# The second product of routed experts in three one-pass matmuls, with its weight slice split for each tile, and 71 tiles for 72

## What was changed

The number of tiles falls by one. `gatedT` and the slice of `w3` that a tile needs are each split into a high part, made by a ScalarE copy to float32r, and a low part, made by a VectorE subtraction; the slice is split anew for every tile into two alternating buffers. `out` issues three matmuls for each of its four chunks. The Silu result goes into `gated` itself, where the gate overwrites it. ScalarE and VectorE read four expert numbers every four tiles, as TensorE did and still does.

```diff
-TILES = 2 * T // P + E
+TILES = 2 * T // P + E - 1
...
-        act_h = s.sb("act_h", [P, 2, H0])
         gated = s.sb("gated", [P, 2, H0])
-        gatedT = s.sb("gatedT", [P, 2, H0])
+        gatedT = [s.sb(f"gatedT{i}", [P, 2, H0], F32R) for i in range(2)]
+        w3_now = [s.sb(f"w3_now{i}", [P, 2, H0 // P * D], F32R) for i in range(2)]
...
+        def load_experts(engine, t, lag, experts):
+
+            first = (t.round + (t.slot + lag) // 4) * 4 + (PAD - lag)
+            _, experts[:] = nc.values_load_multi_w_load_instructions(
+                k.plan[0:1, 1, bass.ds(first, 4)], engines=[engine], min_val=0, max_val=E - 1)
...
             def out(t):
                 i = t.slot % 2
-                expert = experts[(t.slot + OUT) % 4]
-                pe.wait_ge(q.g_copied, t.count)
+                pe.wait_ge(q.g_lo, t.count)
+                pe.wait_ge(q.w3_lo, t.count)
                 if t.after(2):
                     pe.wait_ge(q.y_ready, t.before(2))
                 for c in range(H0 // P):
-                    mm = pe.matmul(y_ps[:, i, 0:D], gatedT[:, i, c * P:(c + 1) * P],
-                                   w3[:, bass.ds(expert * (H0 // P * D) + c * D, D)],
-                                   start=(c == 0), stop=(c == H0 // P - 1))
+                    mm = three_passes(pe, y_ps[:, i, 0:D], [part[:, i, c * P:(c + 1) * P] for part in gatedT],
+                                      [part[:, i, c * D:(c + 1) * D] for part in w3_now],
+                                      start=(c == 0), stop=(c == H0 // P - 1))
                 mm.then_inc(q.y_done, 1)
...
-                    act.wait_ge(q.gated_ready, t.before(2))
-                act.activation(act_h[:, i, :], h1_ps[:, i, :], ACT.Silu).then_inc(q.act_ready, 1)
-
-            def copy_gated(t):
+                    act.wait_ge(q.g_turned, t.before(2))
+                act.activation(gated[:, i, :], h1_ps[:, i, :], ACT.Silu).then_inc(q.act_ready, 1)
+
+            def g_hi(t):
                 i = t.slot % 2
                 act.wait_ge(q.g_turned, t.count)
                 if t.after(2):
                     act.wait_ge(q.y_done, t.before(2))
-                act.activation(gatedT[:, i, :], g_ps[:, :], ACT.Copy).then_inc(q.g_copied, 1)
+                act.activation(gatedT[0][:, i, :], g_ps[:, :], ACT.Copy).then_inc(q.g_hi, 1)
+
+            experts = []
+
+            def w3_hi(t):
+                if t.after(2):
+                    act.wait_ge(q.y_done, t.before(2))
+                act.activation(w3_now[0][:, t.slot % 2, :],
+                               w3[:, bass.ds(experts[(t.slot + 8) % 4] * W3, W3)], ACT.Copy
+                               ).then_inc(q.w3_hi, 1)
+
+            def body(at):
+                t = at(8)
+                if t and (not experts or (t.slot + 8) % 4 == 0):
+                    load_experts(mybir.EngineType.Activation, t, 8, experts)
+                run(at, (6, x_hi), (7, silu), (8, g_hi), (8, w3_hi))
...
+            def g_lo(t):
+                i = t.slot % 2
+                dve.wait_ge(q.g_hi, t.count)
+                dve.tensor_tensor(gatedT[1][:, i, :], g_ps[:, :], gatedT[0][:, i, :].bitcast(F32),
+                                  ALU.subtract).then_inc(q.g_lo, 1)
+
+            experts = []
+
+            def w3_lo(t):
+                i = t.slot % 2
+                dve.wait_ge(q.w3_hi, t.count)
+                dve.tensor_tensor(w3_now[1][:, i, :], w3[:, bass.ds(experts[(t.slot + 8) % 4] * W3, W3)],
+                                  w3_now[0][:, i, :].bitcast(F32), ALU.subtract).then_inc(q.w3_lo, 1)
+
+            def body(at):
+                t = at(8)
+                if t and (not experts or (t.slot + 8) % 4 == 0):
+                    load_experts(mybir.EngineType.DVE, t, 8, experts)
+                run(at, (11, copy_y), (8, gate), (6, x_lo), (8, g_lo), (8, w3_lo))
```

More of the change, by code:

```diff
@@ L1304, in expert_tiles @@
             "turned h1_done h2_done act_ready gated_ready")
-        (q.g_turned, q.g_copied, q.y_done, q.y_ready) = s.sems(
-            "g_turned g_copied y_done y_ready")
+        (q.g_turned, q.g_hi, q.g_lo, q.w3_hi, q.w3_lo, q.y_done, q.y_ready) = s.sems(
+            "g_turned g_hi g_lo w3_hi w3_lo y_done y_ready")
         HIDDEN, OUT = 7, 9
+        W3 = H0 // P * D
         DEPTH = 11
         block = s.block()
+        def load_experts(engine, t, lag, experts):
+            first = (t.round + (t.slot + lag) // 4) * 4 + (PAD - lag)
+            _, experts[:] = nc.values_load_multi_w_load_instructions(
+                k.plan[0:1, 1, bass.ds(first, 4)], engines=[engine], min_val=0, max_val=E - 1)
         def plan_at(eng, which, t, top):
@@ L1330, in _ @@
             for i in range(4):
-                sp.wait_ge(y_stored[i], 16 * (TILES // 4))
+                sp.wait_ge(y_stored[i], 16 * len(range(i, TILES, 4)))
         @block.gpsimd
@@ L1363, in hidden @@
                 pe.wait_ge(q.x_lo, t.count)
-                expert = experts[(t.slot + HIDDEN) % 4 + BEHIND]
+                expert = experts[(t.slot + HIDDEN) % 4]
                 for w, out, done, free in ((w1, h1_ps, q.h1_done, q.act_ready),
@@ L1379, in turn_gated @@
                 if t.after(1):
-                    pe.wait_ge(q.g_copied, t.before(1))
+                    pe.wait_ge(q.g_lo, t.before(1))
                 for c in range(H0 // P):
@@ L1392, in out @@
                 for c in range(H0 // P):
-                    mm = pe.matmul(y_ps[:, i, 0:D], gatedT[:, i, c * P:(c + 1) * P],
-                                   w3[:, bass.ds(expert * (H0 // P * D) + c * D, D)],
-                                   start=(c == 0), stop=(c == H0 // P - 1))
+                    mm = three_passes(pe, y_ps[:, i, 0:D], [part[:, i, c * P:(c + 1) * P] for part in gatedT],
+                                      [part[:, i, c * D:(c + 1) * D] for part in w3_now],
+                                      start=(c == 0), stop=(c == H0 // P - 1))
                 mm.then_inc(q.y_done, 1)
-            BEHIND = OUT - HIDDEN
             experts = []
             def body(at):
[L1404 to L1412, removed]
+                t = at(HIDDEN)
+                if t and (not experts or (t.slot + HIDDEN) % 4 == 0):
+                    load_experts(mybir.EngineType.PE, t, HIDDEN, experts)
                 run(at, (6, turn_x), (7, hidden), (8, turn_gated), (9, out))
@@ L1442, in _ @@
                     act.activation(hi[:, e, :], lo[:, e, :].bitcast(F32), ACT.Copy).then_inc(q.w_hi, 1)
-            pipeline(act, TILES, DEPTH, 4,
-                     lambda at: run(at, (6, x_hi), (7, silu), (8, copy_gated)))
+            pipeline(act, TILES, DEPTH, 4, body)
         @block.vector
@@ L1451, in gate @@
                 dve.wait_ge(q.act_ready, t.count)
-                if t.after(2):
-                    dve.wait_ge(q.g_turned, t.before(2))
-                dve.tensor_tensor(gated[:, i, :], h2_ps[:, i, :], act_h[:, i, :],
+                dve.tensor_tensor(gated[:, i, :], h2_ps[:, i, :], gated[:, i, :],
                                   ALU.mult).then_inc(q.gated_ready, 1)
+            def g_lo(t):
[14 more added lines that the diff above has]
+                run(at, (11, copy_y), (8, gate), (6, x_lo), (8, g_lo), (8, w3_lo))
             def copy_y(t):
@@ L1472, in _ @@
                                       ALU.subtract).then_inc(q.w_lo, 1)
-            pipeline(dve, TILES, DEPTH, 4, lambda at: run(at, (11, copy_y), (8, gate), (6, x_lo)))
+            pipeline(dve, TILES, DEPTH, 4, body)
 def prepare_causal(nc, a, k, w):
```

## What the kernel has to compute

```python
gate_out = x @ gate_w
top_v, top_i = jax.lax.top_k(gate_out, TOP_K)        # 2 of 8 experts
...
def swiglu(x, w1, w2, w3):                           # x: tokens x 256, hidden 512
    h = x @ w1
    return h * jax.nn.sigmoid(h) * (x @ w2) @ w3
def one_expert(w1, w2, w3, we):
    return swiglu(x, w1, w2, w3) * we[..., None]
out = jax.vmap(one_expert, in_axes=(0, 0, 0, 2))(ew1, ew2, ew3, w).sum(0)
out = out + swiglu(x, sw1, sw2, sw3)
```

## The kernel as it stood

| what | us |
|---|---|
| median of 3 runs | 1694.27 (1686.53 to 1698.29) |
| profiled execution, span from first to last instruction | 1678.0 (the profile gives no other time for it) |
| TensorE busy in the span | 1388.8 (83%) |
| VectorE busy in the span | 896.0 (53%) |
| ScalarE busy in the span | 630.0 (38%) |
| in the stretch from 800 to 900 us, inside the routed stage: TensorE / VectorE / ScalarE busy | 97.80 / 27.72 / 29.65 |
| granted TensorE clock in that stretch, as a share of full speed | 1.00 |
| four transposes of a gated tile, first start to last end | 0.60 |
| first and last record of the second product, from the start of the span | 626.0 and 1000.6 |

### One profiled run, no edit

The page is one execution under the profiler, slowest core; times in us unless marked ns, Lnnn a source line. Parts: engine busy times, 40 slices in busy tenths (PEclk is TensorE's granted clock), DMA queues, the critical chain, the costliest instruction groups (busy, mean ns, idle before and its releaser), DMA issues. The chain is left out here.

```text
span 1678.0 us, 29853 instructions
## 1 busy us (share of the span) xinstructions
PE 1388.8 (83%) x8304; PEld 1223.2 (73%) x8305; DVE 896.0 (53%) x2317; ACT 630.0 (38%) x1320; POOL 550.5 (33%) x915
## 2 busy tenths in 40 slices
PE   1699999971299939999999982898888897499998
PEld 1699989861288828888888861787777786488887
DVE  3577677751345452222222223476757664488787
ACT  0355455530233343232323221344434443444443
POOL 1466677764400021111111105665646431000000
PEclk7799899985599969999999995599989999799999
DMA  3112222220663111111111113112212101312120
GB/s 85 49 54 78 62 63 62 61 62 19 251 213 100 63 38 48 50 50 50 45 49 50 51 45 95 41 55 58 60 58 60 43 26 45 107 46 70 48 66 26
DMA packets 115446, 109.20 MB, mean 65 GB/s; under 512 B 30512, under 2 KB 102765, under 8 KB 115341
## 3 DMA queue, kind: packets, MB, share of 16 engines
q1 hardware_dynamic: 103261, 77.40, 15.3%
q0 software_dynamic: 12080, 30.59, 5.9%
HBM read 68.66 MB, written 38.97 MB: 64 GB/s over the span
## 5 line engine op out<-in xcount | busy, mean ns | idle before, releaser
L1341 POOL DMA_INDIRECT expert_x<-xn_scratch,expert_ids x72 | 71.1, 988 | 450.5 <-DMA expert_ids<-table_scratch 204.5
L1393 PE MATMUL expert_y_ps<-expert_w,expert_gatedT 128*128 x576 | 136.3, 380 | 1.0 <-DVE expert_y L1461 1.0
L123 PE MATMUL expert_h_ps<-expert_w_hi,expert_xT 128*128 x288 | 120.7, 419 | 0.0
L2377 DVE SCALAR_TENSOR_TENSOR dense_acc<-dense_y_ps,kept_gates,dense_acc 128x256 f32<-128x256 f32 x256 | 106.0, 476 | 20.8 <-PE dense_y_ps L125 20.3
L1465 DVE TENSOR_TENSOR expert_xT<-expert_x_ps,expert_xT 128x256 fp32r<-128x256 f32 x72 | 30.6, 425 | 159.2 <-ACT expert_xT L1423 159.2
L125 PE MATMUL expert_h_ps<-expert_w_hi,expert_xT 128*128 x288 | 114.2, 396 | 0.0
L124 PE MATMUL expert_h_ps<-expert_w_lo,expert_xT 128*128 x288 | 114.1, 396 | 0.0
L1393 PEld LDWEIGHTS expert_y_ps<-expert_w,expert_gatedT 128*128 128x128 f32 x576 | 103.8, 190 | 12.5 <-issue 1.4
L1454 DVE TENSOR_TENSOR expert_gated<-expert_h_ps,expert_act_h 128x512 f32<-128x512 f32 x72 | 49.8, 692 | 115.6 <-PE expert_h_ps L125 115.6
L123 PE MATMUL shared_h_ps<-shared_xT,shared_w 128*128 128x512 f32 x128 | 51.0, 399 | 56.2 <-DVE shared_xT L1225 56.2
L559 POOL TENSOR_TENSOR cross_shifted<-cross_masked,cross_rowmax 128x1232 f32<-128x1232 f32 x32 | 72.1, 2252 | 57.5 <-DVE cross_rowmax L908 57.3
(11 more groups left out here) (299 smaller groups left out, 4335.7 us busy)
## 6 DMA issues: line engine op xcount, KB each, us to landing
y_scratch<-expert_y SPq DMA_DIRECT2D x72, 128.0 KB, 1.9
expert_w_lo<-in_L_ffn_ew POOLq DMA_DIRECT2D x16, 512.0 KB
cross_x<-in_x SPq DMA_DIRECT2D x32, 128.0 KB, 2.2
cross_x_again<-in_x SPq DMA_DIRECT2D x32, 128.0 KB, 2.1
x_scratch<-cross_x SPq DMA_DIRECT2D x32, 128.0 KB, 1.7
xn_scratch<-cross_xn SPq DMA_DIRECT2D x32, 128.0 KB, 2.8
xn1T_scratch<-cross_xn1T SPq DMA_DIRECT2D x32, 128.0 KB, 2.7
shared_xT<-xn1T_scratch SPq DMA_DIRECT2D x8, 512.0 KB, 3.9
```

The source lines that it names most:

```text
L123: pe.matmul(out, left[0], right[0], start=start, stop=False, skip_group_check=True)
L1341: pool.indirect_dma_start(out=x[:, i, :], out_offset=None, in_=k.xn[:, :], in_offset=bass.IndirectOffsetOnAxis(ap=ids[:, i:i + 1], axis=0) ...
L1393: mm = pe.matmul(y_ps[:, i, 0:D], gatedT[:, i, c * P:(c + 1) * P], w3[:, bass.ds(expert * (H0 // P * D) + c * D, D)], start=(c == 0), stop ...
L2377: ins = dve.scalar_tensor_tensor(out=acc[:, g, j, :], in0=y_ps[:, j, 0:D], scalar=k.gates[:, bass.ds(tile(t, j) * X + e, 1)], in1=so_far, ...
```

## Measured

Run time went down by 0.72%.

The changed kernel takes 1675.62 us (median of 14 runs, 1666.45 to 1684.95) beside 1687.15 us for the kernel before on the same chips; the ratio is 0.9928 with a 95% interval of 0.9898 to 0.9957. That is 12 us less (0.0072 x 1687).

The account below looks back on a forecast made before the run. TensorE was taken to set the routed loop's pace, with a chain of waits between engines about as long. 72 x 5.26 = 379 us becomes 71 x 4.95 = 351 us, 27 us less: 1667 us, 8 times in 10 between 1651 and 1688.

Parts of the forecast that it names:

- One tile less is worth one step: Routed loop: one tile of 72 goes, each taking 5.26 us, so 71 remain.
- the twelve one-pass matmuls save 0.46 us a tile: Second product on TensorE: 1.90 us a tile becomes 12 x 0.12 = 1.44 us, so TensorE needs 4.80 us a tile.
- Slice copy and subtraction cost 1.04 and 1.22 us, off TensorE: Each routed tile: ScalarE copies a 128x1024 slice (1.04 us), VectorE subtracts one (1.22 us); both engines have room in sum.
- The ring of copy, split, output copy, gate and transposes: Routed loop: closed chain of waits between TensorE, ScalarE and VectorE, 4.57 us a tile, about 4.85 with hand-overs.
- Reading the expert numbers comes on top: VectorE in the routed loop: its new read every four tiles adds to the closed chain of about 4.85 us.
- the period is 4.95 us: Routed loop: time from one tile to the next, put at 4.95 us where it was 5.26.
- The forecast's strongest counter-case: Routed loop: expert-number reads and dynamic addresses cost VectorE 0.6 us a tile, 5.4 us per tile, kernel 1699 us.

## Looking back

### Why the prediction had the way right and the gain too large

The forecast was 27 us less, from 71 steps (one tile each) of 4.95 us in place of 72 of 5.26. The kernel got 12 us faster (ratio 0.9928), and the routed loop 11.7 us shorter. That is within 1% of the time before, to which the forecast gave 0.21; it gave 0.72 to over 1%. The time of 1675.62 us lies only 9 us above the forecast's 1667, but part of that is luck: the forecast took its 27 us from 1694, and the kernel before took 1687 us when it ran beside the changed one.

The main cause of the missing gain is the read of four expert numbers that the change adds to VectorE's program, every four tiles. It stands between the slice subtraction and the output copy, lasts 2.1 us, and stops VectorE for 1.50 us of them; the gate comes late, TensorE waits about 0.7 us for it, and one step in four takes 6.12 us where the others take 4.88 (without this read it takes 5.27, as TensorE has a read of its own in it). With the read alone moved to a place where VectorE waits anyway, the loop fell from 378.2 to 361.7 us (362.3 in a second trace) and the ratio to the kernel before to 0.987; with the read left out and the split kept it was 361.5 us.

- *One tile less is worth one step.* Right: with 71 tiles alone the loop was 6.2 us shorter, for 5.3 forecast.
- *TensorE sets the pace, and the twelve one-pass matmuls save 0.46 us a tile.* The mechanism held, the size did not: a plain step fell from 5.18 to 4.88 us, 0.30 less, and the mean step, with VectorE's read out of the way, from 5.26 to 4.94. The forecast took 1.90 us for the old product from busy time, which holds the tail of the last matmul, while the next instruction already runs. From first start to next start it took 1.73 us, the new form 1.52. The Trainium skill, "FP8 and Floating Point Precision", section "TensorE Precision Notes", has true FP32 take four passes through the array; four such products are then 16 passes, and the twelve one-pass matmuls an estimated 0.75 of their time. The trace does not bear this out: it has 1.52 / 1.73 = 0.88.
- *Slice copy and subtraction cost 1.04 and 1.22 us, off TensorE.* Right (1.05 and 1.23 us). In plain steps they cost TensorE nothing; with no split for each tile at all the plain steps were as long, and the loop 359.3 us, 2 to 3 us below the kernels with the read moved or left out, by its first and last steps.
- *The ring of copy, split, output copy, gate and transposes is as long as TensorE's work, 4.85 us.* Too long: in a plain step the gate was done 0.40 us before TensorE turned it, so an estimate of the ring without the read is 4.88 - 0.40 = 4.48 us, and TensorE sets the pace there. VectorE's instructions follow each other about 0.08 us before the one ahead ends (start to start 1.14 us for a subtraction of 1.23), so hand-overs there cost less than nothing.
- *Reading the expert numbers comes on top, and the period is 4.95 us.* This term failed. The forecast left 0.10 us a tile for it. The period, from the first to the last transposes of a gated tile, was 5.17 us (70 steps in 361.8 us), and 4.94 us once the read was out of the ring: it cost 0.23 us a tile. The forecast's 4.95 thus fits a kernel without the read, and that by chance: it took TensorE's saving too large and the ring too long. The forecast's strongest counter-case, VectorE losing 0.6 us a tile to this read inside the ring, was the right mechanism at a smaller size: the read took back 16.5 of the 22.0 us that the rest of the change is worth without it (383.7 us with 71 tiles alone, 361.7 us with the read moved).
- *TensorE reads its expert numbers as before.* The forecast had no term for it, but TensorE's read fell from six numbers to four. Its step in four was about 0.70 us longer than the others before, and 0.39 us with VectorE's read moved. Over some 16 rounds that is an estimated 5 of the 22.0 us, which are thus not all the new product's. No run changed this read alone.

On the read the Trainium skill, "DMA: Bandwidth & Descriptors", section "Latency and other measured facts", gives a floor of about 600 ns for `tensor_load`. The trace agrees on VectorE, where the load of the four numbers took 0.97 us (median), and not on TensorE, where it took 0.40; there the measurement decides.

The same read stopped VectorE for 1.50 us behind the slice subtraction, 2.24 us behind a subtraction of 0.69 us (with no split for each tile), and 2.09 us as a second read. Its own length is 2.1 to 2.2 us each time. What differs is how much of it runs under the instruction ahead: 0.8 us, 0.2 us (from 786.1 us, while that instruction ended at 786.27) and nothing; about 0.2 us lie between its end and the copy.

What is not settled: why the load of the same four numbers takes 0.97 us on VectorE and 0.40 on TensorE, and what TensorE's shorter read is worth by itself.

### What to carry to other kernels

A read into registers is not in any busy column: in the timeline it shows as idle time with no releaser, and only the view of its own line shows its length. Here it cost as much as an instruction of the engine. Before such a read goes into an engine's program, find a place where that engine waits for another one in every step, and put it there. And when an engine's share of a step is replaced, take the old cost from start to next start, not from busy time.

### What the runs showed of the hardware that was not expected

VectorE read four numbers every four tiles in the ring and lost 1.50 us to it each time (24.5 us in 17 waits ahead of the output copy over the whole loop). Less than half of the read's 2.1 us is the load (0.97 us); the rest are the four register operations and bounds checks that follow it, 0.28 us a number from start to start. The load took 0.91 us on ScalarE and 0.40 us on TensorE, and 1.64 us for TensorE's six numbers in the kernel before.

A wait can cost more than its length. With the read doubled TensorE waited 2.79 us at a time; in the 2.8 us that followed its granted clock was 0.65 on average, between its two levels of 2.4 and 1.2 GHz, and 0.80 in the 3.6 us behind them. Its one-pass matmuls started 0.21 us apart instead of 0.12, and the next step took 1.54 us longer; an estimate from the clock is 0.35 x 2.8 + 0.20 x 3.6 = 1.7 us. In the changed kernel, where it waits about 0.7 us at a time, the granted clock from 640 to 960 us stayed at 1.00.
